# A four-layer graph kernel: the hand-over from the first to the second layer is reordered

**Profiler page.** How to read it: one execution, slowest core, us unless ns; L and a number is a source line. 1 busy time by engine, 2 the same in 40 slices (tenths; PEclk the granted TensorE clock), 3 DMA queues, 4 the chain that set the end, 5 groups by cost and what they waited for, 6 DMA issues and landing times. The chain is left out here.

```text
span 2680.7 us, 22213 instructions
## 1 busy us (share of the span) xinstructions
PE 958.8 (36%) x5713; PEld 685.5 (26%) x5713; DVE 1713.5 (64%) x3686; ACT 455.5 (17%) x929; POOL 1855.3 (69%) x1976
## 2 busy tenths in 40 slices
PE   0350000011138488888733333333022023532331
PEld 0350000011138355555422222222011012321121
DVE  3300000177758669999878887888788848876752
ACT  0120000000006233434212212111122102111100
POOL 6777777777742457777457776777677757777776
PEclk9995555555558678888855555555555566666665
DMA  5981000011101211111122222222222211111100
GB/s 110 203 277 20 2 2 2 7 15 14 15 6 31 50 51 34 41 50 37 24 52 62 63 64 61 66 61 56 41 52 53 40 17 23 19 19 19 19 12 11
DMA packets 216507, 120.68 MB, mean 45 GB/s; under 512 B 165684, under 2 KB 196002, under 8 KB 216417
## 3 DMA queue, kind: packets, MB, share of 16 engines
q1 hardware_dynamic: 154209, 95.91, 13.4%
q0 software_dynamic: 56448, 23.80, 6.1%
q10 hardware_dynamic: 5760, 0.02, 0.1%
HBM read 70.36 MB, written 52.04 MB: 46 GB/s over the span
## 5 line engine op out<-in xcount | busy, mean ns | idle before, releaser
L461 POOL DMA_INDIRECT P<-tab_o,i_safe x392 | 388.0, 990 | 146.6 <-issue 123.9
L461 POOL DMA_INDIRECT Z<-tab_b,i_ptr x196 | 200.0, 1020 | 143.4 <-DMA tab_b<-Z 78.1
L461 POOL DMA_INDIRECT Z<-tab_o,i_ptr x196 | 191.6, 978 | 76.6 <-issue 76.6
L461 POOL DMA_INDIRECT P<-tab_r,i_safe x196 | 191.5, 977 | 69.9 <-issue 61.1
L571 POOL DMA_INDIRECT out<-P,i_out x196 | 195.3, 996 | 59.7 <-issue 59.7
L1439 PE MATMUL banks<-wide 128*32 128x33 f32 x784 | 45.6, 244 | 532.3 <-DVE wide L1068 532.3
L461 POOL DMA_INDIRECT Z<-aug,i_src x196 | 190.4, 972 | 63.2 <-issue 61.2
L461 POOL DMA_INDIRECT Z<-x,i_dst x196 | 187.2, 955 | 67.8 <-issue 61.5
L487 POOL DMA_INDIRECT aug<-trow,i_aug x196 | 190.4, 971 | 61.2 <-issue 61.2
L1043 DVE TENSOR_TENSOR sw<-dinv,Z 128x14 f32<-128x14 f32 x14 | 2.8, 201 | 353.9 <-DMA Z<-aug,i_src 353.9
L1216 DVE TENSOR_REDUCE msg<-wide 128x64 f32<-128x1024 f32 (+1 forms) x196 | 191.5, 977 | 2.0
(11 more groups left out here) (286 smaller groups left out, 3050.0 us busy)
## 6 DMA issues: line engine op xcount, KB each, us to landing
aug<-wide SPq DMA_DIRECT2D x31, 450.0 KB
dx<-x SPq DMA_DIRECT2D x40, 320.0 KB, 3.1
out<-wide SPq DMA_DIRECT2D x40, 320.0 KB, 2.4
wide<-x SPq DMA_DIRECT2D x31, 400.0 KB
wide<-etype SPq DMA_DIRECT2D x13, 896.0 KB, 5.1
tab_o<-P SPq DMA_DIRECT2D x28, 224.0 KB, 2.1
P<-tab_o,i_safe POOLq DMA_INDIRECT x392, 2.4
tab_o<-Z SPq DMA_DIRECT2D x28, 224.0 KB, 3.3
```

Of the source, the lines that this page charges most:

```text
L461: nc.gpsimd.indirect_dma_start(to(t), None, table, bass.IndirectOffsetOnAxis(ap=index[:, c, t:t + 1], axis=0), bounds_check=limit, oob_is_ ...
```

**Timings so far.**

- median of 3 runs: 2680.12 us (2678.27 to 2684.85)
- the profiled execution: 2682.57 us, span in the trace 2680.7 us
- busy of the span: POOL 1855.3 us (69%), DVE 1713.5 (64%), PE 958.8 (36%), ACT 455.5 (17%)
- mean granted TensorE clock: 0.636 of full speed

**Computes.**

```python
x = _layernorm(x + _L0_gnn_ref(x, src, dst, edge_weight, ...))          # GCN, batch norm, relu
x = _layernorm(x + _L1_gnn_ref(x, ..., rel_emb, src, dst, edge_type_86)) # relations: the "R" stage
x = _layernorm(x + _L2_gnn_ref(x, edge_index, edge_weight))              # three propagations: O1, O2, O3
x = _layernorm(x + _L3_gnn_ref(x, edge_index, ...))                      # irreps: H

# inside L1, per edge: x = h[src], y = h[dst], c = w_comp[etype]
msg = einsum('eb,ebo->eo', c, einsum('ei,bio->ebo', x, weight))
a = tanh(relu(sum((x @ A1_w.T + A1_b) * (y @ A2_w.T + A2_b + rel_emb[etype]), -1) / sqrt(32)))
nei = segment_sum(a * msg, dst);  curr = h[src[last_e]] @ self_loop_weight
h_new = where(in_deg > 0, relu(nei + curr), 0)
```

**Change tried.** The two early dense steps take their scratch from the tile P (`planes`), which no one reads between the end of B and O1, instead of `wide`; GpSimd waits for their stores before O1 gathers into P. SyncE loads the first dense rows and, once the first statistics are done, the types of pair 0 ahead of the B table stores. ScalarE copies the first dense step's turned rows inside the last pair of B and makes the one-hot ahead of the dense steps. TensorE may start the first dense product when the last B products have been read. Pair 0 of R is turned through banks 0 and 1 for both halves in turn, without waiting for the end of the second dense step; both halves are copied to fx, then both are projected.

```diff
@@ -124,7 +124,12 @@
         left = planes[:, PLANES * BLOCK:PLANES * BLOCK + 7 * PAIRS * PT].rearrange("p (k c t) -> p k c t", k=7, t=PT)
         ta, tb, tm, own = left[:, 0:2], left[:, 2:4], left[:, 4:6], left[:, 6]
         wide = sb("wide", [128, WIDE])
-        dxt, dq, do_ = (wide[:, k * DW:(k + 1) * DW] for k in range(3))
+        dense_late = tuple(wide[:, k * DW:(k + 1) * DW] for k in range(3))
+        dense_early = tuple(planes[:, k * DW:(k + 1) * DW] for k in range(3))
+
+        def scratch(k):
+
+            return dense_early if isinstance(k, int) and k < EARLY else dense_late
         dx = sb("dx", [128, DW])[:, :]
         cgs = wide[0:D, 0:6 * D * SH].rearrange("p (k f n) -> p k f n", k=6, f=D)
         bs2 = wide[0:D, 6 * D * SH:7 * D * SH].rearrange("p (f n) -> p f n", n=SH)
@@ -396,7 +401,7 @@
 
             def dense_store(k):
                 hold(sp, d_set, k + 1)
-                sp.dma_start(dense_rows(out, k), do_).then_inc(d_out, 16)
+                sp.dma_start(dense_rows(out, k), scratch(k)[2]).then_inc(d_out, 16)
 
             def dense_load(k):
                 hold(sp, d_y, k)
@@ -406,7 +411,6 @@
                 for j in range(RING):
                     c = RING * r + j
                     store_table("B", tab_b, c, j, chunk(Z, c, DST))
-            rounds(sp, b_round)
 
             def load_types(c):
                 n = min(PAIR, E - c * PAIR) if isinstance(c, int) else PAIR
@@ -422,11 +426,12 @@
                     if not (isinstance(c, int) and c < 3):
                         store_table("R", tab_r, c - 3, 1 - j, chunk(Z, c - 3, DST))
             dense_load(0)
+            sp.wait_ge(gram_done, 1)
+            load_types(0)
+            rounds(sp, b_round)
             for k in dense_alone("R"):
                 dense_load(k + 1)
                 dense_store(k)
-            sp.wait_ge(d_out, 16 * EARLY)
-            load_types(0)
             for r in range(ROUNDS):
                 r_round(r)
             for c in (PAIRS - 3, PAIRS - 2, PAIRS - 1):
@@ -553,6 +558,7 @@
                 if c:
                     scale_r(c - 1)
             scale_r(PAIRS - 2)
+            pool.wait_ge(d_out, 16 * EARLY)
             for name, prev, table in (("O1", "R", tab_r), ("O2", "O1", tab_o1), ("O3", "O2", tab_o2)):
                 for q in range(2):
                     pool.wait_ge(tabled[prev][q], 16 * PAIRS // 2)
@@ -654,11 +660,12 @@
                         leave_b(c + 1)
                     if not last(c + 2):
                         fetch_b(c + 2)
+                    if last(c + 1):
+                        dense_turned(0)
                     root("B", c)
-            rounds(act, b_round)
-
 
             def dense_turned(k):
+                dxt = scratch(k)[0]
                 hold(act, d_turned, k + 1)
                 hold(act, d_prod, k)
                 copy(dxt[:, 0:512], bank[0][:, :])
@@ -666,27 +673,36 @@
 
             def dense_square1(k):
                 hold(act, d_c1, k + 1)
-                nc.scalar.activation(dq, db, ACT.Square).then_inc(d_q1, 1)
-
-            def dense(k):
+                nc.scalar.activation(scratch(k)[1], db, ACT.Square).then_inc(d_q1, 1)
+
+            def dense_middle(k):
 
 
                 hold(act, d_v1, k + 1)
                 nc.scalar.activation(dstd[:, :], dvar[:, :], ACT.Sqrt, bias=eps[:, 1:2], scale=(1.0 + EPS) / D).then_inc(d_s1, 1)
                 hold(act, d_x2, k + 1)
-                nc.scalar.activation(dq, da, ACT.Relu, scale=1.0 - ALPHA).then_inc(d_relu, 1)
+                nc.scalar.activation(scratch(k)[1], da, ACT.Relu, scale=1.0 - ALPHA).then_inc(d_relu, 1)
                 if not final(k) and not (isinstance(k, int) and k == EARLY - 1):
                     dense_turned(k + 1)
+
+            def dense_again(k):
                 hold(act, d_c2, k + 1)
-                nc.scalar.activation(dq, da, ACT.Square).then_inc(d_q2, 1)
+                nc.scalar.activation(scratch(k)[1], da, ACT.Square).then_inc(d_q2, 1)
                 hold(act, d_v2, k + 1)
                 nc.scalar.activation(dstd[:, :], dvar[:, :], ACT.Sqrt, bias=eps[:, 1:2], scale=(1.0 + EPS) / D).then_inc(d_s2, 1)
 
-            dense_turned(0)
-            for k in dense_alone("R"):
-                dense_square1(k)
-                dense(k)
-            act.wait_ge(d_out, 16 * EARLY)
+            def dense(k):
+                dense_middle(k)
+                dense_again(k)
+            rounds(act, b_round)
+
+            def take_q(c, j, h):
+                hold(act, q_set, 2 * c + h + 1)
+                for b, lo, hi in ((bank[2], 0, 4), (bank[3], 4, TILES)):
+                    q = b[:, 0:(hi - lo) * QW].rearrange("p (t w) -> p t w", w=QW)
+                    copy(cur[:, j, TILES * h + lo:TILES * h + hi], q[:, :, 0:D])
+                    op = copy(qs[:, TILES * h + lo:TILES * h + hi], q[:, :, D:])
+                op.then_inc(q_out, 1)
 
             def fetch_r(c, j):
                 for h in range(2):
@@ -694,12 +710,7 @@
                     evacuate("R", 2 * c + h, h, 2 * D)
                     if h == 0:
                         hold(act, q_used, c)
-                    hold(act, q_set, 2 * c + h + 1)
-                    for b, lo, hi in ((bank[2], 0, 4), (bank[3], 4, TILES)):
-                        q = b[:, 0:(hi - lo) * QW].rearrange("p (t w) -> p t w", w=QW)
-                        copy(cur[:, j, TILES * h + lo:TILES * h + hi], q[:, :, 0:D])
-                        op = copy(qs[:, TILES * h + lo:TILES * h + hi], q[:, :, D:])
-                    op.then_inc(q_out, 1)
+                    take_q(c, j, h)
 
             def squash(c):
                 hold(act, dot_set, c + 1)
@@ -718,8 +729,21 @@
                 for h in range(2):
                     op = nc.scalar.activation(oh[:, h], oh[:, h], ACT.Relu, scale=-1.0, bias=ones[:, 0:1])
                 op.then_inc(types_set, 1)
+
+            def first_rows(h):
+
+                a, b = turns[0]
+                act.wait_ge(turned["R"], h + 1)
+                copy(fx[0:2 * D, h, 0:512], a[0:2 * D, :])
+                copy(fx[0:2 * D, h, 512:CHUNK], b[0:2 * D, 0:CHUNK - 512]).then_inc(fx_set["R"], 1)
             one_hot(0)
-            fetch_r(0, 0)
+            for k in range(2):
+                dense_square1(k)
+                dense(k)
+            for h in range(2):
+                first_rows(h)
+            take_q(0, 0, 0)
+            take_q(0, 0, 1)
             squash(0)
 
             def deviation(c, slot):
@@ -1166,7 +1190,7 @@
 
             def dense_spread1(k):
                 hold(dve, d_q1, k + 1)
-                v.tensor_reduce(dvar[:, :], groups(dq), AX.X, ALU.add).then_inc(d_v1, 1)
+                v.tensor_reduce(dvar[:, :], groups(scratch(k)[1]), AX.X, ALU.add).then_inc(d_v1, 1)
 
             def dense_norm1(k):
                 hold(dve, d_s1, k + 1)
@@ -1176,7 +1200,7 @@
 
             def dense_second(k):
                 hold(dve, d_relu, k + 1)
-                v.scalar_tensor_tensor(db, dq, 1.0, da, ALU.min, ALU.add)
+                v.scalar_tensor_tensor(db, scratch(k)[1], 1.0, da, ALU.min, ALU.add)
                 settle()
                 v.tensor_reduce(dsum[:, :], groups(db), AX.X, ALU.add)
                 settle()
@@ -1184,14 +1208,14 @@
 
             def dense_spread2(k):
                 hold(dve, d_q2, k + 1)
-                v.tensor_reduce(dvar[:, :], groups(dq), AX.X, ALU.add).then_inc(d_v2, 1)
+                v.tensor_reduce(dvar[:, :], groups(scratch(k)[1]), AX.X, ALU.add).then_inc(d_v2, 1)
 
             def dense_norm2(k):
                 hold(dve, d_s2, k + 1)
                 v.reciprocal(dr[:, :], dstd[:, :])
                 settle()
                 hold(dve, d_out, 16 * k)
-                v.scalar_tensor_tensor(groups(do_), groups(da), -1.0, over(dr[:, :]), ALU.mult, ALU.mult).then_inc(d_set, 1)
+                v.scalar_tensor_tensor(groups(scratch(k)[2]), groups(da), -1.0, over(dr[:, :]), ALU.mult, ALU.mult).then_inc(d_set, 1)
 
             for k in dense_alone("R"):
                 for part in (dense_first, dense_spread1, dense_norm1, dense_second, dense_spread2, dense_norm2):
@@ -1449,10 +1473,10 @@
             pe.wait_ge(vv_set, 1)
             t_.matmul(bank[6][:, 128:128 + D], ones[0:32, :], vv[:, :], start=True, stop=True).then_inc(square_done, 1)
 
-            def turn(name, rows, h, k):
+            def turn(name, rows, h, k, to=None):
 
                 for t in range(TILES):
-                    b = turns[h][t // 4]
+                    b = turns[h if to is None else to][t // 4]
                     op = t_.transpose(b[0:k, 128 * (t % 4):128 * (t % 4) + 128], rows[:, TILES * h + t, 0:k], idn[:, :])
                 op.then_inc(turned[name], 1)
 
@@ -1482,6 +1507,8 @@
                 op.then_inc(d_turned, 1)
                 hold(pe, d_xt, k + 1)
                 hold(pe, d_y, k)
+                if isinstance(k, int) and k == 0:
+                    pe.wait_ge(bn_used, 2 * PAIRS)
```

(8 more changed lines are left out.)

**Forecast.** The prediction took VectorE to bound R (301.7 busy of 330 us), so starting R 20 us sooner would reach the kernel's end. With GpSimd's closeness costing 0 to 3 us, it summed to -20, little given back: 2661 us, range 2653 to 2672.

**After the run.** Run time stayed within half a per cent, down by 0.38%.

| | before | after |
|---|---|---|
| median of 6 runs | 2681.41 us (2675.06 to 2684.85) | 2670.27 us (2667.42 to 2673.20) |
| ratio | | 0.9962, 95% interval 0.9951 to 0.9972 |
| VectorE's first pair of R begins (trace) | 961.09 | 939.93 |
| GpSimd's first gather of O1 (trace) | 1362.90 | 1353.62 |
| span of the profiled execution | 2680.7 | 2671.3 |

A forecast was written before the change was run, and what follows sets the result against it.

The forecast's parts named there:

- the hand-over: Between first stage and R: VectorE's waits of 11.56 and 27.38 us shrink, so its R work begins at about 941, 20 us sooner.
- the lead: VectorE's 20 us earlier start of R, claimed to pass on to R's end, the later gathers and the kernel's end.
- run 6 us closer behind VectorE: In R: GpSimd starts pair 0's centring only 14 us earlier, so it follows VectorE more closely; expected cost 0 to 3 us.
- strongest way to no gain: In R: TensorE gets the lower clock for longer, VectorE waits inside pairs, the 20 us are lost: 2680; same time, chance 0.11.
- GpSimd setting the pace throughout: If GpSimd, not VectorE, set the pace throughout, the gain would be 14 us and the time 2666; no separate chance given.

**Why half of the forecast came true.**

**What bounds the hand-over: right.** The forecast read two waits of VectorE between the first stage and R (the second layer, worked through in 14 pairs of edge chunks), one of 11.56 us for the first dense product and one of 27.38 us for ScalarE, and said that dense steps and pair 0's gathers would now both end near 922 and R begin at 941. The dense steps ended at 922.5, the first turn of pair 0 began at 921.2, and VectorE began R at 939.9, 21.2 us earlier than before.

**That the lead would pass through R: wrong, and this is the step that failed.** The forecast took R for VectorE's stage, since VectorE was busy for 301.7 of 330 us of it. It saw that GpSimd, busy with gathers until 974.4 in any case, would win only 14 us (it won 13.1) and run 6 us closer behind VectorE, and priced that at 0 to 3 us without giving a reason. It cost 11.9 us: R grew from 400.0 to 411.8 us. No queue of GpSimd's results ran dry: in the trace of the changed kernel VectorE waits directly for GpSimd once in R, 0.9 us, as before. In the stretched pairs GpSimd slows VectorE without either waiting for the other on a semaphore. Its loop was the slower one already before the change: 28.9 us a pair in which it waited for no other engine, against VectorE's 27.5. The busy share hid this, since GpSimd's pauses between two gathers and ahead of a centring (0.30 and 1.31 us) count as idle. So it drifts back. When its centring begins 16 to 17 us into VectorE's pair, its arithmetic lies under VectorE's scan and small copies. These lengthen (four copies from 0.7 to 0.9 us up to 1.65 and more), GpSimd's loop grows to 29.4 to 30 us, and VectorE's pair becomes as long as that loop. Before the change that state held for pairs 9 to 11, after it from pair 5 to 11.

**The main cause is GpSimd's place behind VectorE.** Holding GpSimd back by 7 us at its first centring in the kernel before, with nothing else changed, gave R 411.6 us, as long as in the changed kernel, and cost 11.5 us in all (2689.6 against 2678.0). Taking 4 of 14 gathers a pair out of R from pair 4 on, so that GpSimd no longer trails, put the changed kernel 20.0 us below the kernel before with the same omission, against 11 us with all gathers, and R was equally long in both (404.3 and 405.5 us).

**The two other outcomes that the forecast priced.** Its strongest way to no gain, a lower clock of TensorE through R, did not come: the mean granted clock over R was 0.86 before and after. But the lower level fell more often into products that VectorE was waiting for, and those waits grew from 3.9 to 11.6 us. Ten added products a pair kept the granted clock there at 1.00 and brought the waits down to 4.4 us; R was still 8.9 us longer in the changed kernel than in the kernel before with the same products (406.0 and 397.1 us). The clock is thus the smaller part, and for most of it a consequence: with GpSimd held back in the kernel before, these waits grew to 13.1 us as well. The other outcome, GpSimd setting the pace throughout and 14 us gained, came nearer: of the 13.1 us by which its first centring in R is earlier, 10 were left at its eleventh, as its own loop had grown, and O1 began 9.3 us earlier.

**On the interference.** The Trainium skill says in "SBUF — State Buffer", section "Who interferes with whom", that VectorE and GpSimd share one pair of ports and that an instruction of VectorE with two SBUF inputs contends for it with a GpSimd instruction that reads SBUF. By the same section of the Trainium skill copies can contend in the two-port modes, and reductions on this chip never do. The traces agree in which instructions are hit: a scan with two SBUF inputs grew from 1.09 to 2.49 us when GpSimd scaled a pair under it, and four copies from 0.67 to as much as 2.17, while the seven reductions of the basis took the same 8.47 us a pair in the fast and in the stretched pairs. Which mode these copies ran in no run here shows. The Trainium skill says there too that the engine that issues first holds the pair for its whole instruction while the other is blocked. By the recorded starts the scan did not keep to that: the one of 2.49 us had begun 0.58 us before the scaling of 0.95 us and was held up all the same, and it ended 1.9 us after the scaling's start, as did scans that began 0.5 us behind a scaling and took 1.39 us.

**What the runs showed beyond expectation.**

Less work for GpSimd made the kernel before slower, by 0.15% (0.05 to 0.24%). GpSimd then waits for VectorE and scales finished pairs near VectorE's scan: in four pairs the scan takes 2.2 to 2.5 us instead of 1.09, in most others VectorE waits 1.1 to 1.4 us for products, and pairs of 27.5 us became 28.7.

Ten useless products a pair made the changed kernel about 10 us faster (2659.6 against 2670.3). Of the 13.7 us between the two profiled executions 5.8 lie in R, where TensorE now kept its higher clock in the products that VectorE waits for; what made the rest of it stays open. In the kernel before, the same products changed the time by less than its noise (ratio 0.9998, 0.9983 to 1.0012).
